# New order tables for five engines in a two-layer decoder kernel on eight cores

### Which function is being tuned?

```python
# layer 0
h = layer_norm(x);  x = x + self_attn(h, mask) + (ctx @ Wg.T + bg)
h = layer_norm(x);  x = x + relu(h @ W1.T + b1) @ W2.T + b2          # 1024 hidden
# layer 1
h = layernorm(x);   x = x + block_sparse_self_attn(h)   # causal; blocks of 64 kept by a router that reads sequence 0
h = layernorm(x);   x = x + cross_attn(h, ctx)
h = layernorm(x);   x = x + relu(h @ ff_w1.T + ff_b1) @ ff_w2.T + ff_b2

# each attention, per head
p = softmax(q @ k.T * scale + mask);  o = p @ v
```

### Which lines change?

Each engine's string in `ORDER` is replaced by another with the same letters in the same numbers. Nothing else differs: the instructions, shapes, buffers and semaphores are those of before. On PE 588 of 950 places hold another letter, on ACT 348 of 653, on DVE 373 of 641, on GpSimd 134 of 190 and on the DMA-issuing engine 21 of 49. The tables were computed outside the kernel by a scheduler that has a rule for PE's clock; the rule itself is no part of the program.

Most letters move by a few places: each s, t, a or f on PE by at most nine. At the start the 10th, 11th and 12th letter u on PE come 12, 11 and 5 places later. After 75 letters, and again after 125, PE has done the same number of each letter in both tables.

```diff
--- before.py
+++ after.py
 ORDER = {
     "tensor": (
-        "uububbubbuubbusbubusstusbtasbttsbusasstabbusataattuutassstautsatausatssautsausuttuasstatatstaasftsas"
-        "fbattassbbfsfttfftsababassttafbabtasaffsttssfafftaftftasafsfsfttbsasfaftsatfsaftfsfsftaatfbbaatfsfff"
-        "statsbbtaatafbbstaffsabtsfsfsfafsatfftbfftbsffssatatfbabffsffbftbatsffstafastfbbssaattbbfastffatsast"
...
+        "uububbubbuubbuusbusssbtstbtsastbabuasttasbbtussuutauatsatsusatsutasatsatasutautuasutsstaatsataftssaa"
+        "fbsstabtsbfftstffaatbbsasttsafbastaffbtastsfsfatfsfsataatffstfsaffttfsabffatssatffstfafasbbtstffaaff"
+        "tsatbbsasaattfbbtffasabstfssaftfffftfsbfsatbfftsbfafbafasstffbatfbtssfftfstfabsabatatsbafbsatfftasat"
...
     ),
     "scalar": (
-        "wuwunuwtwuuwbuuwbwuukwbnwwutuwkeuuhuewbhweewhwuhewbuuhebewuhueewwheuwuwhuhwweehwhuuuehuwwehuhueeehhe"
...
+        "uwwnuwutbwuuwwuunbuuwkwbwuwwuetukeuwheuhbehwhewwubehuwehwuueweuhwbuhwuweheeuwhwuuehwewhuuhuheeehuwhe"
...
     ),
     "vector": (
-        "gnuyuutynybuyybyybytyumymumlymbulmmlmbyulmlmsluyumylbuylmlmuslymlmumlsmylmlyuyuymmlylmlslmnlmmmllsmt"
...
+        "gnyuutunyybyuybyybymtmumlmylmbuymlulbmmmlyuylmsumyuylulmmylyulsmblymulmlsmlyumylumlyymlmslnlmlmmlstm"
...
     ),
     "gpsimd": (
-        "pnkuubunbuurbuubukbuuooupbuoponkuuobnornbfobrffforokbrnonbfrobfnokffbononbforrrfbfofbononbfbrofffobo"
-        "nornbbfforffobornobbnrooboobobnobboboboononbrofobforffbroonbobobnboofbroffrrofonorofoffnfr"
+        "pnnubuuuukbbuukubruobuuobpuoonrruobnkobufpobfnkfofrobronnbbfrfnofkfobonorrnfobfbfforobnbnorrfobfoffb"
+        "ononbfobffforbroobnbnooborbbooonbobrboorboobnonofrbfoffboobnbroobnrobofbfoforfonoofoffnfrr"
     ),
     "sync": (
-        "mcxkkmkkxmxckxkwmkmkckckkkcckkkkkkckckkkkckksksss"
+        "cmxmkkkkxmxcxkwmkkmckkckkckkckkkckkkckkckkkskksss"
     ),
 }
```

More of the change, by code:

```diff
@@ L111 @@
     "tensor": (
-        "uububbubbuubbusbubusstusbtasbttsbusasstabbusataattuutassstautsatausatssautsausuttuasstatatstaasftsas"
-        "fbattassbbfsfttfftsababassttafbabtasaffsttssfafftaftftasafsfsfttbsasfaftsatfsaftfsfsftaatfbbaatfsfff"
-        "statsbbtaatafbbstaffsabtsfsfsfafsatfftbfftbsffssatatfbabffsffbftbatsffstafastfbbssaattbbfastffatsast"
-        "afbfftsfsftsfatafasfftaffbstsfaftftsaffatbsatsfftsafftsabbtasatbsbaftsaatffsbtfsasftfatasftsfftassaf"
-        "ftfafstaftsaftsaffttsafsfbtbfasfffstsabbatstabfatbaatsffsbaftfstsaffftfatsbasftffsstaaftbfasftsffatt"
@@ new lines @@
+        "fbsstabtsbfftstffaatbbsasttsafbastaffbtastsfsfatfsfsataatffstfsaffttfsabffatssatffstfafasbbtstffaaff"
+        "tsatbbsasaattfbbtffasabstfssaftfffftfsbfsatbfftsbfafbafasstffbatfbtssfftfstfabsabatatsbafbsatfftasat"
+        "fssffftafbstafatfstasfffsftsatfffsatfatfastbbsfafsstffbatbastatbsbfstaasatfftsabsfftsfftaasftfaatfst"
+        "sffatafssfftastabftffstfbatsasffffbstabattssabftbaaatffssabafftsftsfftftssaffastfbtfatsbssaafatfffts"
+        "asftsatbbtsasfaftbbtasstataabstassbtaastsbtsatbaftsstabaasbtsftftsaastasbtbstaastbstsatabatstasabats"
@@ L122 @@
+        "atsftasbbtaatsfstfastbbsaattasbstatsbsaasttsabatstbastaastbaststsbtafsatsabstabfafsatstttabssastfaat"
+        "sstaffsatsbftfaatfsatftasbsbftfaatsftfssffastatfsaftsaftfsfatstabsbftsafatsbbtsatabatasbsatastbsftsa"
+        "abtsftfastabsbtatsaatsbfbtsastffsaatatfsfsatfsfttasfafsatstaffsffstatfstaaastfsfftsftaastsaftsfattsa"
+        "astfasattfftaaaffaffzfffzzfffffzffffffffffffffffff"
     ),
     "scalar": (
-        "wuwunuwtwuuwbuuwbwuukwbnwwutuwkeuuhuewbhweewhwuhewbuuhebewuhueewwheuwuwhuhwweehwhuuuehuwwehuhueeehhe"
@@ L125 @@
[L125 to L129, removed]
@@ L130 @@
-        "hheefhhegheheehtehhehehehnhetehhefghfgtfgfgntfgfgfgfg"
+        "uwwnuwutbwuuwwuunbuuwkwbwuwwuetukeuwheuhbehwhewwubehuwehwuueweuhwbuhwuweheeuwhwuuehwewhuuhuheeehuwhe"
+        "ehehhehuhnetetthehbeheehehbnhethheefghebehfhegehehnfheghehfgeehtehehtethbehehhebnhethbnefhgteefghhef"
+        "eghnhbefghtehetthehbeeehehbhnhtebhefgnhhefeghehefhghteefgheheehthtehebehehbehhnbtehehnfgehehfgeheehf"
+        "hehgethfgeehhehettbheheehbhnehetbhhnfgetehfeghehfeehgheefhgehbhehethehbheeehbhehehtnehetheehnhehbeht"
@@ L131 @@
+        "heehbehehehehebehhetheheehhebhehethnebheheehhebhehtehehetehhehehbehheehehbethhehebehheehhenehtehtehn"
+        "feghehethefehghbehehfegheefghheehhetehhebehehbehhtnhetehehetheehbhehebhhenhetehbehefhgehefheheghefeh"
+        "gheefhgheheheehtehheheehhnhetehhefghfgtfgfgntfgfgfgfg"
     ),
     "vector": (
-        "gnuyuutynybuyybyybytyumymumlymbulmmlmbyulmlmsluyumylbuylmlmuslymlmumlsmylmlyuyuymmlylmlslmnlmmmllsmt"
-        "ttmllbmlmfnmllsbmnlltmmlmsbmllmllmlsmmmllmlmstmlflmltmtslbmlfmnlmlbnnlstmlbmmmlltbsmlmbmllmmbtfltltm"
@@ new lines @@
+        "ttlmlbmmlfnllmsbmltlmlnmsmlmbmllmlmslmlmlmlmslmtfmltltmmbllsfmnllmbnlstmlbmmltbmlmlnblmmlsmbtlfmltmt"
+        "lmslbmmfnllbslmltmnlmmlsbmlmllmmlmlsmtlmflmltsmtlmblmlfnmlbmsllmntmlbmmlsllmmlmllmslmtlmmlsmlfmlttbl"
+        "lmmfnmlsblmnmltblslmmmltmllmsmlmlmlmlmbslfmlmtlmlmblsfmlnmlblmsmtlmlnmtlmlmsmllbmlmstlmlmblmlmlfmlsb"
+        "mlmlmtlmlsmlnlmsmlblmlmtblmmlfmlslmblmlmtsmlmltmllmslmmlblmlmslmlmbmltlmslmbfmllnmnmllsmmltlmtmlmsll"
+        "mtlmmlsmllbmmmllmsllmmllmftmllmsbmlfmlnbslmtlmlmtsmllmmtlmlblmflsnmlbmmlltmmsllmblmlmslmlmlmsmmllmll"
@@ L140 @@
+        "mlmslmfmltmlmlmflnsllmmltmslllstzntffffff"
     ),
     "gpsimd": (
-        "pnkuubunbuurbuubukbuuooupbuoponkuuobnornbfobrffforokbrnonbfrobfnokffbononbforrrfbfofbononbfbrofffobo"
-        "nornbbfforffobornobbnrooboobobnobboboboononbrofobforffbroonbobobnboofbroffrrofonorofoffnfr"
+        "pnnubuuuukbbuukubruobuuobpuoonrruobnkobufpobfnkfofrobronnbbfrfnofkfobonorrnfobfbfforobnbnorrfobfoffb"
+        "ononbfobffforbroobnbnooborbbooonbobrboorboobnonofrbfoffboobnbroobnrobofbfoforfonoofoffnfrr"
```

### Where does the old version spend its time?

The page is one execution under the profiler, slowest core; times in us unless marked ns, Lnnn a source line. Parts: engine busy times, 40 slices in busy tenths (PEclk is TensorE's granted clock), DMA queues, the critical chain, the costliest instruction groups (busy, mean ns, idle before and its releaser), DMA issues.

```text
span 503.1 us, 13444 instructions; the slowest of 8 cores (499.0 to 503.1 us)
## 1 busy us (share of the span) xinstructions
PE 452.3 (90%) x4610; PEld 413.0 (82%) x4610; DVE 406.4 (81%) x1264; ACT 403.6 (80%) x934; POOL 217.6 (43%) x308
## 2 busy tenths in 40 slices
PE   3879899899798999999998998898889989999887
PEld 3768787789797988998998986786769978897786
DVE  2646887898598799599788699999998899989522
ACT  4437966889688778988969889899899888997743
POOL 3663441546346615715526545252245432461440
PEclk9966755899899999999999999999999999999999
DMA  7494833222202303112312122225311122220000
GB/s 208 109 169 136 160 103 86 59 80 57 70 14 72 85 4 83 34 38 60 85 38 76 38 65 65 64 64 128 81 27 44 33 75 70 81 64 23 2 22 22
DMA packets 55720, 35.14 MB, mean 70 GB/s; under 512 B 5986, under 2 KB 51939, under 8 KB 55652
## 3 DMA queue, kind: packets, MB, share of 16 engines
q1 hardware_dynamic: 49748, 25.88, 20.4%
q10 hardware_dynamic: 5904, 8.39, 6.9%
HBM read 12.75 MB, written 1.05 MB: 27 GB/s over the span
## 4 chain that ended last, share of the span: by engine, by line
PE 42%; DVE 22%; SPq 8%; issue 8%; ACT 7%; DMA 6%; POOL 5%; ACTq 1%; DVEq 0%; PEldq 0%; POOLq 0%
PE PT L1058 9%; PE T L1016 7%; DVE PL L837 7%; PE T L1018 6%; PE T L1017 6%; DMA KS<-parts 5%; PE SC L1047 5%; SPq L504 4%; DVE PR L818 4%; SPq L506 4%; PE T L988 3%; PE AV L1075 3%; DVE nmax L812 2%; PE T L1095 2%; ACT PR L674 2%
## 5 line engine op out<-in xcount | busy, mean ns | idle before, releaser
L837 DVE TENSOR_TENSOR PL<-PT,PH 128x512 f16<-128x512 f32 (+1 forms) x208 | 131.6, 642 | 16.5 <-ACT PH L661 16.2
L661 ACT ACTIVATE PH<-PT 128x512 f16<-128x512 f32 (+1 forms) x208 | 115.9, 566 | 31.7 <-PE PT L1058 27.4
L1058 PE MATMUL PT<-ident,PR 128*128 128x128 f32 x768 | 126.9, 290 | 9.9 <-DVE PL L837 7.4
L674 ACT ACTIVATE PR<-PR,nmax 128x256 f32<-128x256 f32 (+1 forms) x288 | 121.2, 482 | 9.9 <-DVE nmax L818 9.7
L1058 PEld LDWEIGHTS PT<-ident,PR 128*128 128x128 f32 x768 | 90.4, 148 | 19.8 <-ACT PR L674 11.0
L1047 PE MATMUL SC<-KS,QS 96*128 96x256 bf16 (+1 forms) x416 | 79.1, 278 | 14.8 <-DMA KS<-parts 9.5
L1016 PE MATMUL T<-XH,WH 128*128 128x256 f32 x232 | 74.2, 320 | 2.0 <-DVE XL L857 1.2
L818 DVE CUSTOM_DVE_ANT_0 PR<-SC,mask_add 128x256 f32<-128x256 f32 x160 | 60.7, 419 | 18.1 <-PE PT L1058 9.9
L1075 PE MATMUL AV<-V,PH 128*128 128x49 bf16 x768 | 67.2, 188 | 8.0 <-DVE osum L830 4.3
L594 POOL TENSOR_TENSOR hl<-hf,hh 128x512 fp32r<-128x512 f32 x32 | 41.1, 1284 | 64.5 <-ACT hh L751 64.4
L1075 PEld LDWEIGHTS AV<-V,PH 128*128 128x128 f16 x768 | 54.3, 98 | 15.6 <-DVE osum L830 7.1
(11 more groups left out here) (137 smaller groups left out, 1084.6 us busy)
## 6 DMA issues: line engine op xcount, KB each, us to landing
QS<-parts SPq DMA_DIRECT2D x156, 64.0 KB, 2.8
KS<-parts SPq DMA_DIRECT2D x144, 64.0 KB, 2.7
X<-weights ACTq DMA_DIRECT2D x17, 256.0 KB, 3.6
ctx_tok<-ctx_in SPq DMA_DIRECT2D x9, 256.0 KB, 3.3
spare<-weights ACTq DMA_DIRECT2D x6, 256.0 KB, 3.0
hf<-weights ACTq DMA_DIRECT2D x6, 256.0 KB, 3.9
X<-x SPq DMA_DIRECT2D x5, 256.0 KB, 3.5
mask_add<-mask SPq DMA_DIRECT2D x5, 256.0 KB, 4.2
```

The source lines that it names most:

```text
L661: act.activation(PH[j % RING_T][:, blocks(a), :], PT[j % 2][:, blocks(a), :], ACT.Copy).then_inc(sem("p_high"), 1)
L674: ins = act.activation(probs, scored, ACT.Exp, bias=nmax[:, j % RING_P, qt:qt + 1], scale=-1.0)
L837: dve.tensor_tensor(PL[j % RING_T][:, at, :], PT[j % 2][:, at, :], PH[j % RING_T][:, at, :], ALU.subtract).then_inc(sem("p_low"), 1)
L1058: ins = pe.transpose(PT[j % 2][:, block_of(kc, qt), :], PR[:, j % RING_P, qt, kc * P:(kc + 1) * P], ident[:, :])
```

### How long did it take before?

| | before |
|---|---|
| device time, median of three runs | 506.82 us |
| device time of the profiled execution | 504.91 us |
| its span on the slowest core (core 1) | 503.1 us |
| spans of all cores | 499.0 to 503.1 us |
| mean granted TensorE clock, core 1 | 0.942 |
| busy: PE, DVE, ACT, GpSimd | 452.3, 406.4, 403.6, 217.6 us |
| PE's idle time at L1047 behind the stacking of keys (DMA) | 9.5 us |
| PE's idle time at L1058 behind DVE's low half (L837) | 7.4 us |

### Did it help?

New time over old: 0.9866, so faster.

The new tables take 499.9 us (median of three runs, 498.17 to 500.46) against 506.82 us before: a ratio of 0.9866, with a 95% interval of 0.9824 to 0.9908. That is 6.9 us faster. The profiled execution's slowest core is core 6 with 498.6 us (before: core 1, 503.1 us); the median of the eight cores' spans went from 501.3 to 495.9 us.

The account below looks back on a forecast made before the run. The prediction took PE at half speed to bound the start, with DVE capping the gain, and PE's gaps to limit the body. 506.8 us less 3.4 us in the start and nothing in the body gave about 503.5 us, range 493 to 512.

Parts of the forecast that it names:

- step 3: Start: with full clock back, DVE's 15.40 of 20 us caps the pace; 15 us shrink to about 11.6, 3.4 us saved.
- Step 1: Start, 60 to 80 us: PE, busy 19.01 of 20 us at clock 0.50, bounds the kernel; start products are 16.6 us.
- Step 2: Start: three thin start products moved 5 to 12 places back bring full clock back some 15 us earlier.
- Step 4: Body, 160 to 480 us: order matters only within some 23 us of PE's gaps; nothing expected on balance, 1% either way easy.
- The other side: Near 100 us: delayed weights open a PE gap, 15 us more at half speed cost about 7 us: 514 us; slower: 0.30.
- one term, the clock: Start: full clock returning some 15 us earlier was the only gain counted, 3.4 us saved.

### Why was the prediction right in its direction and wrong in its reasons?

**The main cause.** The new order took 6.9 us off 506.82 us, and as far as the intervals tell all of it in the first 190 us: with the new strings to 190 us and the old ones behind, the kernel took 499.83 us, against 499.9 us with the whole new table. By the timed ratios 0.45 per cent (2.3 us) was made before 125 us (new strings to there alone: 503.44 us) and 0.76 per cent (3.9 us) between 125 and 190 us; by the median core of the profiled executions it was 2.8 and 2.7 us. Most of the first part is made before 70 us: with the new strings to there alone the kernel took 503.99 us.

In the first part the new order keeps DVE (VectorE) at work: DVE's idle time from 40 to 80 us fell from 8.4 to 3.3 us (median of the cores), while PE (TensorE) stayed at half speed from 60 to 80 us nearly as before. In the second it shortens PE's waits: PE's idle time between the ends of the 25th and the 65th head was 6.2 us with the new start alone and 3.4 us with the new strings to 190 us, and the difference of 2.8 us is what the median core gained (2.7 us). With the new start alone four of eight cores also fell to half speed for 3.4 us where PE's wait for the scores of the 41st head ended, and took 85.6 us from the end of the 33rd head to that of the 65th, against 83.8 us on the other four. With the new strings to 190 us no core fell there (one did at 154 us), which fits that the timed gain, set by the slowest core, is larger there than the median core's. The places of the gain are shown by the spliced runs; that DVE's idle time and PE's waits are the cause is read from the traces. Of the first part, less half speed could make up to 1.8 us, an estimate from the price in step 3 below.

**Step 1: PE at half speed bounds the start.** The prediction read this from a PE that was busy for 19.01 of 20 us at a granted clock of 0.50. This held for the old order on most cores. When the start products were made 56 columns wide under the old order, full clock came back early on four of eight cores, and those ended at 496.9 us in the mean, the other four at 501.7 us: 4.8 us for 18.8 us less half speed. One reading in it was off: the start products at line 988 are the largest item of the chain of waits over all 90 us (16.6 us), but half of that lies before 55 us. In the slow stretch from 55 to 92 us the turns come first (28.5 per cent, start products 22.1).

**Step 2: moving three thin start products back brings full clock back some 15 us earlier.** This step failed. The three come later in the string, but not in time: on the slowest cores they start at 55.3, 59.2 and 64.2 us, against 59.5, 61.0 and 67.6 us before. Four cores of the new kernel stayed at half speed from about 56 to 90 us without a break, on the other four it lifted for about 3.4 us, and all eight were back at full clock at 89 to 92 us, against 90 to 94 us. Half speed in the first 110 us fell from 47.8 to 41.0 us in the median, about half of it before 55 us.

**Step 3: 15 us are worth 3.4 us, capped by DVE.** That is 0.23 us for each microsecond of half speed, and with 56 columns wide start products under the old order it was 0.26 between the two groups of cores, and 0.23 over the 64 core spans of eight executions. So the price was right and the amount wrong: at 0.26 the 6.8 us would be worth 1.8 us. Under the new order no such price is seen: with wide products there, half speed fell by another 8.6 us and the time stayed (499.54 us, ratio 0.9879 against 0.9866; the 25th head ended at 104.9 and 104.8 us). This fits DVE, the cap that the prediction put on the gain, being the limit itself by now: DVE is busy for 18.20 of 20 us from 60 to 80 us on the slowest core, where it was 15.40. No run made DVE faster to test it.

The Trainium skill, in "Perfetto Trace Analysis" under "Identifying the Most-Contended Engine", says that for TensorE the matmul busy share is not a good measure of how close one is to the roofline, while for VectorE occupancy is a fair one. This case's traces agree on TensorE: with the wide products under the old order, a core at half speed from 60 to 80 us was busy for 18.88 us with 127 matmul instructions, and a core mostly at full clock for 16.46 us with 155. For VectorE, its 15.40 us before left room that the new order used (18.20 us).

The Trainium skill, in "Perfetto Trace Analysis" under "Optimization Strategy", says that a kernel can have several regimes with different most-contended engines, and that interleaving them may help. This case's traces show two such regimes before: from 75 to 80 us PE was busy for 5.00 us and DVE for 3.20, from 95 to 100 us PE for 4.33 and DVE for 4.81. In the first of them DVE is busy for 4.56 us under the new order.

**Step 4: nothing on balance in the body.** This failed for 125 to 190 us; behind 190 us nothing clear of noise was found. The prediction took its bound from PE's 23 us of gaps in 320 us, from 160 us on, and so left out the stretch just behind the start. There the old order brings PE to the scores of the 41st head before their keys have been stacked: a wait of 0.6 to 2.6 us on every core. With the new start alone PE came earlier and waited for 1.5 to 2.4 us, so part of what the start had won was lost there: a lead of 3.4 us at the 33rd head was 2.8 us at the 41st. The new string puts two more feed-forward halves, a turn and a product by the values ahead of those scores, and the wait is gone or at most 1.1 us. Behind 190 us, the new and the old order run equally fast within the intervals of the timed ratios (0.9866 and 0.9879). The median of the core spans over three executions each, 494.75 us with the whole new table and 496.05 us with the new strings to 190 us, leaves room for a microsecond there; three executions are too few to tell.

**The other side: later start products hold up the weights and open a new gap near 100 us.** No such gap came. PE's idle time from 80 to 100 us fell from 1.3 to 0.6 us, and the 33rd head ended 3.1 us earlier.

**The size.** The sum was 3.4 us and the measured gain 6.9 us. The forecast had one term, the clock, which by the prices above gave 1.8 us or less; the missing terms are DVE's idle time in the start and PE's waits behind it. That the time still fell the forecast way, and inside a range of 493 to 512 us, owes more to luck and to a wide range than to the mechanism. What stays open: which of the moved letters feeds DVE in the start wasn't separated, and the part of the clock in the start's gain is an estimate, not a measurement.

### What carries over to other kernels?

An in-order table gains where an engine waits at a letter, so list the waits stage by stage, the ones just behind a stage that you speed up too: here a lead of 3.4 us lost 0.6 us at a wait for stacked keys, and the stretch behind the start then gave as much again as the start. A slow clock costs only what no other engine limits (0.23 to 0.26 us for each us at half speed under the old order, nothing seen under the new one); ask what the next limiter would leave, and test the clock by changing it without the order. Look at all cores: a change that helps most of them does little for the time while one stays slow. And the strings of all engines belong together: with the old ones to 125 us and the new ones behind, one GpSimd letter that came before its load cost PE 6.39 us and made the kernel 1.2 per cent slower than the old table.

### What did the runs show of the hardware?

The same instructions in the same order can have different clocks on different cores: with wide products under the old order four cores were granted 0.969 to 0.975 in the mean and four 0.946 to 0.959. After a wait PE can fall to half speed on some cores and not on others: with the new strings to 125 us it waited for 1.5 to 2.4 us for the scores of the 41st head, and four of eight cores fell to 0.50 for 3.4 us where that wait ended. And a PE that is busy without a gap can stay at 1.2 GHz: from 75 to 80 us it was busy 5.00 of 5.00 us at 0.50 in both kernels, within a stretch of some 34 us at that level.
